# Second expert stage with its second product turned round in three rounded terms

**Profiler page.** The page is one execution under the profiler, slowest core; times in us unless marked ns, Lnnn a source line. Parts: engine busy times, 40 slices in busy tenths (PEclk is TensorE's granted clock), DMA queues, the critical chain, the costliest instruction groups (busy, mean ns, idle before and its releaser), DMA issues. The chain is left out here.

```text
span 1118.6 us, 20695 instructions
## 1 busy us (share of the span) xinstructions
PE 1068.2 (95%) x7118; PEld 840.8 (75%) x7118; DVE 786.7 (70%) x1917; ACT 567.5 (51%) x990; POOL 600.9 (54%) x507
## 2 busy tenths in 40 slices
PE   8999999999999998989998999989999989999997
PEld 6667777777777765745666899877999976769897
DVE  7566777867778677759995899967899875831112
ACT  3577777677777654514444433245444433552431
POOL 5375777767777646436776143466666644521110
PEclk9899999999999999989999999989999999999999
DMA  6135123211232000022200233182545401001110
GB/s 144 45 90 153 45 46 86 44 44 44 44 87 45 1 1 1 1 68 64 68 24 1 72 87 94 37 179 68 127 102 130 112 2 57 1 1 38 39 38 19
DMA packets 116141, 65.69 MB, mean 59 GB/s; under 512 B 91386, under 2 KB 111204, under 8 KB 116068
## 3 DMA queue, kind: packets, MB, share of 16 engines
q1 hardware_dynamic: 116068, 64.75, 24.2%
HBM read 63.99 MB, written 0.52 MB: 58 GB/s over the span
## 5 line engine op out<-in xcount | busy, mean ns | idle before, releaser
L486 POOL TENSOR_TENSOR l_probs_low<-l_probs,l_probs_high 128x512 fp32r<-128x512 f32 x96 | 128.7, 1340 | 128.4 <-ACT l_probs L437 128.3
L436 ACT ACTIVATE l_probs_high<-ps 128x512 fp32r<-128x512 f32 (+1 forms) x208 | 124.7, 600 | 85.7 <-PE ps L312 84.3
L2620 DVE SCALAR_TENSOR_TENSOR X<-ps,gates,X 128x128 f32<-128x128 f32 x328 | 88.5, 342 | 107.1 <-PE ps L2491 106.8
L559 DVE TENSOR_REDUCE l_mx<-ps 128x1 fp32r<-128x1602 f32 x60 | 109.5, 1825 | 62.4 <-PE ps L275 62.4
L2548 ACT ACTIVATE e_hid<-ps,e_b 128x1024 f32<-128x1024 f32 x68 | 75.8, 1116 | 117.0 <-PE ps L2481 117.0
L587 DVE TENSOR_TENSOR l_probs_low<-l_probs,l_probs_high 128x512 fp32r<-128x512 f32 (+1 forms) x112 | 119.0, 1067 | 17.0 <-ACT l_probs L437 16.7
L2491 PEld LDWEIGHTS ps<-e_w,e_hid 128*128 128x128 f32 x1088 | 125.4, 192 | 5.4 <-ACT e_hid L2548 1.9
L2491 PE MATMUL ps<-e_w,e_hid 128*128 128x128 f32 x1088 | 127.1, 276 | 1.3 <-ACT e_hid L2548 1.3
L437 ACT ACTIVATE l_probs<-ps 128x512 f32<-128x512 f32 (+1 forms) x208 | 123.9, 595 | 0.0
L310 PE MATMUL ps<-l_u_high,l_ctxT_high 97*128 97x512 f32 (+1 forms) x208 | 90.0, 433 | 1.3 <-issue 0.8
L2411 POOL CAST e_w_high<-e_w 128x128 fp32r<-128x128 f32 (+1 forms) x41 | 14.8, 360 | 140.9 <-issue 83.7
(11 more groups left out here) (379 smaller groups left out, 2486.2 us busy)
## 6 DMA issues: line engine op xcount, KB each, us to landing
l_ctxT<-in_ctxT SPq DMA_DIRECT2D x32, 600.4 KB, 4.9
ctx_nat<-in_ctx SPq DMA_DIRECT2D x16, 576.0 KB
l_ctx<-in_ctx SPq DMA_DIRECT2D x16, 576.0 KB
wide_context<-in_ctx SPq DMA_DIRECT2D x9, 576.0 KB
e_w<-in_w SPq DMA_DIRECT2D x18, 256.0 KB, 3.1
e_w<-in_w SPq DMA_DIRECT2D x64, 64.0 KB, 2.0
e_context<-in_ctx SPq DMA_DIRECT2D x7, 576.0 KB
X<-in_x SPq DMA_DIRECT2D x1, 512.0 KB, 4.0
```

Of the source, the lines that this page charges most:

```text
L436: nc.scalar.activation(ph[0:r, s, :], score, ACT.Exp).then_inc(probs_high, 1)
L486: return nc.gpsimd.tensor_tensor(out, x, high, ALU.subtract)
L559: nc.vector.tensor_reduce(mx[:, b, r:r + 1], ps[:, MAXB:MAXB + 4, :].rearrange("p c n -> p (c n)")[:, 0:CTX + 1], axis=AX.X, op=ALU.max).t ...
L2620: V.scalar_tensor_tensor(out=m.X[:, tile, :], in0=ps[:, bank + tile // 4, (tile % 4) * P:(tile % 4 + 1) * P], scalar=m.gates[:, tile, e:e ...
```

**Old kernel.**

| | before |
|---|---|
| median of 3 runs | 1118.32 us |
| the profiled execution: its own time | 1120.38 us |
| its span on the core | 1118.6 us |
| TensorE busy, of the span | 1068.2 us (95%) |
| VectorE busy | 786.7 us (70%) |
| GpSimd busy | 600.9 us (54%) |
| ScalarE busy | 567.5 us (51%) |
| chain that ended last, most of it | TensorE 11%, of which the second product's line (2491) 6% |

**Task.**

```python
gates = top2(sigmoid(x @ router_w.T)); gates /= gates.sum(-1) + 1e-6     # 8 per row, 6 of them zero
for e in range(8):
    X += gates[:, e] * (relu(x @ ew1[e] + eb1[e]) @ ew2[e] + eb2[e])
X += relu(x @ sw1 + sb1) @ sw2 + sb2                                     # shared, no gate
```

**Patch.** The second expert stage gets a function of its own. There the second product is turned round: the weights of the expert stand still and the hidden values stream, 512 rows at a time, so that its sum has the output columns on the partitions; it is made in three rounded terms, for which GpSimd splits the weights, ScalarE writes the hidden values twice (rounded, and in full) and VectorE subtracts the two. A row's gate now lies along the free axis, so TensorE spreads each expert's gates over all partitions with a product (two matmuls), which takes a turn among the two PSUM pairs of the first product, and ScalarE copies it out. VectorE multiplies the sum by it and GpSimd adds up the experts; at the end TensorE turns the sum back. In the first expert stage the first seven tiles are routed, rounded and split in the stage before. The prologue of the second context attention normalises the queries in two halves of four tiles, and issues the first scores ahead of some products of the second batch's keys.

```diff
                 output(PAIRS - 1)
-                keep_busy(nc, m, 5, 10)
-                norm.copied.wait(pe, 1)
+                norm.copied.wait(pe, 2)
+                ahead.route(pe, m.wr0, range(norm.SPLIT))
+                keep_busy(nc, m, 5, 4)
                 norm.turn(pe, 2, 2)
                 keep_busy(nc, m, 5, 6)
 
+                ahead.round_rows(act, 0, norm.SPLIT * P)
                 norm.copy(act, 2, 2)
                 norm.copied.wait(act, 3)
+                early = slice(0, norm.SPLIT)
+                nc.vector.tensor_tensor(m.X[:, early], m.X[:, early], m.AO[:, early], ALU.add)
+                ahead.rest_of_rows(dve, 0, norm.SPLIT * P, 1)
...
+                def latents(lo, hi):
+                    for t in range(lo, hi):
+                        ins = nc.tensor.matmul(ps[:, t // 2, (t % 2) * 2 * P:(t % 2 + 1) * 2 * P],
+                                               m.xT[:, t * P:(t + 1) * P], m.wlkv1[:], start=True, stop=True)
+                    return ins
+
+                def turn_queries(half):
+                    pe.wait_ge(q_ready, half + 1)
+                    for t in range(4 * half, 4 * half + 4):
+                        ins = nc.tensor.transpose(ps[:, 6 + half, (t % 4) * P:(t % 4 + 1) * P], qn[:, t, :], m.ident[:])
+                    ins.then_inc(q_made, 1)
                 pe.wait_ge(buffers_set, 3)
                 for p in range(4):
                     keys(pe, 0, p)
                 pe.wait_ge(w_copied, 8)
-                for t in range(PAIRS):
-                    ins = nc.tensor.matmul(ps[:, t // 2, (t % 2) * 2 * P:(t % 2 + 1) * 2 * P], m.xT[:, t * P:(t + 1) * P],
-                                           m.wlkv1[:], start=True, stop=True)
-                ins.then_inc(q_made, 1)
-                for t in range(PAIRS):
-                    pe.wait_ge(q_ready, 1)
-                    ins = nc.tensor.transpose(ps[:, 6 + t // 4, (t % 4) * P:(t % 4 + 1) * P], qn[:, t, :], m.ident[:])
-                    if t % 4 == 3:
-                        ins.then_inc(q_made, 1)
+                latents(0, 2)
+                turn_queries(0)
+                latents(2, PAIRS).then_inc(q_made, 1)
+                pe.wait_ge(qbd_ready, 1)
+                pe.wait_ge(q_squared, 3)
+                queries_through_keys(pe, 0, (0,))
+                turn_queries(1)
+                queries_through_keys(pe, 0, (1,))
                 for p in range(2):
-                    keys(pe, 1, p)
-                pe.wait_ge(qbd_ready, 4)
-                queries_through_keys(pe, 0)
-                for p in range(2, 4):
                     keys(pe, 1, p)
                 pe.wait_ge(u_copied, 2)
                 pe.wait_ge(vlat_ready, 2)
                 EARLY = 4
...
+                act.wait_ge(buffers_set, 5)
+                place(0, 3)
+                act.wait_ge(q_made, 4)
                 latents = ps[:, 0:4, :].rearrange("p c (t v d) -> p (c t) v d", t=2, v=2)
-                act.wait_ge(q_summed, 1)
+                act.wait_ge(q_summed, 2)
                 A.activation(sq, latents[:, :, 0, :], ACT.Square).then_inc(q_squared, 1)
-                act.wait_ge(buffers_set, 5)
-                for half in range(2):
-                    act.wait_ge(q_made, half + 3)
-                    A.activation(qbd[64:P, 8 * half:8 * half + 8, 1, :],
-                                 ps[64:P, 6 + half, :].rearrange("p (b i) -> p b i", i=S), ACT.Identity, scale=gain_col[64:P]
-                                 ).then_inc(qbd_ready, 1)
-                act.wait_ge(buffers_set, 6)
-                A.copy(vlat[:, :, 0:P], latents[:, :, 1, :]).then_inc(vlat_ready, 2)
-                for p in range(2):
-                    square_keys(act, 1, p)
                 act.wait_ge(buffers_set, 9)
                 copy_u(act, 0)
-                for p in range(2, 4):
+                A.copy(vlat[:, :, 0:P], latents[:, :, 1, :]).then_inc(vlat_ready, 2)
+                copy_u_of_latents(act, 0)
+                place(1, 5)
+                for p in range(4):
                     square_keys(act, 1, p)
                 for c in range(1, 4):
                     copy_u(act, c)
+                    copy_u_of_latents(act, c)
...
+    def route(self, pe, wr, tiles):
+        E = wr.shape[1]
+        for t in tiles:
+            ins = self.nc.tensor.matmul(self.m.ps[:, 4, 32 * t:32 * t + E], self.m.xT[:, t * P:(t + 1) * P], wr[:],
+                                        start=True, stop=True)
+        return ins
+
+    def round_rows(self, act, lo, hi):
+        self.nc.scalar.copy(self.xh[:, lo:hi], self.m.xT[:, lo:hi]).then_inc(self.xh_ready.sem, 1)
+
+    def rest_of_rows(self, dve, lo, hi, step):
+        self.xh_ready.wait(dve, step)
+        self.nc.vector.tensor_tensor(self.xl[:, lo:hi], self.m.xT[:, lo:hi], self.xh[:, lo:hi], ALU.subtract
+                                     ).then_inc(self.xl_ready.sem, 1)
...
+                fl.route(pe, wr, range(first, PAIRS)).then_inc(made.sem, 1)
                 pe.sem_inc(down_made.sem, 2)
 
-                xh_ready.wait(pe, 1)
-                xl_ready.wait(pe, 1)
+                xh_ready.wait(pe, pieces)
+                xl_ready.wait(pe, pieces)
...
+def wide_experts_stage(nc, m, name, n_experts, E, top, wr, b2, fl):
...
+        hid, hidh, hidl = sb("hid", [P, 2, ROWS]), sb("hid_high", [P, CH, ROWS], F32R), sb("hid_low", [P, CH, ROWS], F32R)
+        w2h, w2l = (sb(n, [P, SLOTS, CH, D], F32R) for n in ("w2_high", "w2_low"))
+        spread, part, acc = sb("spread", [P, 2, ROWS]), sb("part", [P, 2, ROWS]), sb("acc", [P, ROWS])
...
+        uses = [(0, c) for c in range(CH)]
+        for e in range(n_experts):
+            for c in range(CH):
+                if e + 1 < n_experts:
+                    uses.append((e + 1, c))
+                if c == 1 and e < E:
+                    uses.append((e, "gates"))
+        use_of = {what: n for n, what in enumerate(uses)}
...
+                def up(e, c):
+                    n, i = use_of[e, c], e % SLOTS
+                    if c == 0:
+                        weights_split.wait(pe, 2 * e + 2)
+                    if n >= 2:
+                        h_ready.wait(pe, 2 * (n - 1))
+                    for half in range(2):
+                        out = ps[:, 2 * (n % 2) + half, :]
+                        w, x = slice(c * P, (c + 1) * P), slice(half * BANK, (half + 1) * BANK)
+                        nc.tensor.matmul(out, w1h[:, i, w], xh[:, x], start=True, stop=False)
+                        nc.tensor.matmul(out, w1h[:, i, w], xl[:, x], start=False, stop=False)
+                        ins = nc.tensor.matmul(out, w1l[:, i, w], xh[:, x], start=False, stop=True)
+                    ins.then_inc(up_made.sem, 1)
+
+                def down(e, c):
+                    i = e % SLOTS
+                    low_ready.wait(pe, CH * e + c + 1)
+                    if c == 0:
+                        second_split.wait(pe, 2 * e + 2)
+                        if e >= 2:
+                            weighted.wait(pe, e - 1)
+                    for half in range(2):
+                        out, x = ps[:, 4 + 2 * (e % 2) + half, :], slice(half * BANK, (half + 1) * BANK)
+                        nc.tensor.matmul(out, w2h[:, i, c, :], hidh[:, c, x], start=c == 0, stop=False)
+                        nc.tensor.matmul(out, w2h[:, i, c, :], hidl[:, c, x], start=False, stop=False)
+                        ins = nc.tensor.matmul(out, w2l[:, i, c, :], hidh[:, c, x], start=False, stop=c == CH - 1)
+                    ins.then_inc(down_made.sem, 1)
+
+                def spread_gates(e):
+                    n = use_of[e, "gates"]
+                    gates_low.wait(pe, 1)
+                    h_ready.wait(pe, 2 * (n - 1))
+                    for half in range(2):
+                        ins = nc.tensor.matmul(ps[:, 2 * (n % 2) + half, :], select[:, e, :],
+                                               gsplit[:, half * BANK:(half + 1) * BANK], start=True, stop=True)
+                    ins.then_inc(up_made.sem, 1)
+
+                up(0, 0)
+                up(0, 1)
+                less_ready.wait(pe, 1)
+                up(0, 2)
+                up(0, 3)
+                gates_ready.wait(pe, 1)
+                for t in range(PAIRS):
+                    ins = nc.tensor.transpose(ps[0:E + 1, 6 + t // 4, (t % 4) * P:(t % 4 + 1) * P],
+                                              m.gates[:, t, 0:E + 1], m.ident[:])
+                ins.then_inc(turned.sem, 1)
+                for e in range(n_experts):
+                    for c in range(CH):
+                        if e + 1 < n_experts:
+                            up(e + 1, c)
+                        if e == 1 and c == 0:
+                            gT_ready.wait(pe, 2)
+                        down(e, c)
+                        if c == 1 and e < E:
+                            spread_gates(e)
+                for half in range(2):
```

(153 more changed lines are left out.)

128 lines of the change are left out of this document (111 added, 17 removed).

**Estimate beforehand.** TensorE was taken to bound the second expert stage: 8 us more there, about 2 for its first expert, less about 2 (head) and 1 (prologue), +7 us in all. Forecast 1125 us, 8 times in 10 between 1111 and 1138 us; slower: 0.74.

**After the run.** Slower: a run takes 1.6% more time than it did.

The changed kernel takes 1135.94 us in the median of four runs (1134.84 to 1136.78), the kernel before 1117.55 us beside it: a ratio of 1.0156, 95% interval 1.0139 to 1.0173. That is 17.4 us more (0.0156 x 1117.55); the two medians taken alone lie 18.4 us apart, which is inside the interval. A longer time was forecast, but longer by only 6.7 us.

The account below looks back on a forecast made before the run.

Parts of the forecast that it names:

- the body: Second expert stage: 123.4 us against 115.5 us before, 8 us more, as TensorE waits for ScalarE's two passes.
- the first expert: Second expert stage: the first expert's hidden values wait for the router on VectorE, adding about 2 us.
- the head of the first expert stage: It routes one tile late instead of eight, giving back about 2 us.
- the prologue: Second context attention: counted as giving back 1 us, since its longest stop, 4.0 us, is on a tile left alone.
- the mechanism of the body: Second expert stage: one buffer and the gates' turn make TensorE wait for two ScalarE passes; an iteration becomes 14.0 us.
- Sum: +7 us: Whole kernel: 8 us for the second expert stage, about 2 for its first expert, less about 2 and 1 given back.
- what is given back: Head of the first expert stage, about 2 us, and prologue of the second context attention, 1 us, subtracted from the loss.
- The way to the other side: Second expert stage: ScalarE's two passes hide behind TensorE, the stage takes 107 us and the kernel 1107 us; no own chance.
- a way up: Lower clock behind each TensorE stop, matmuls at 0.42 instead of 0.23 us, pushing the kernel towards 1138 us; no own chance.

**Why the prediction was right in direction and too small.**

**What the prediction said.** It counted 8 us more for the body of the second expert stage, because TensorE would stop in every gated expert until ScalarE had read a chunk twice; 2 us more for the first expert; 3 us less from the head of the first expert stage and the prologue of the second context attention; 7 us more in all, 1125 us. The kernel came out at 1135.94 us, 17.4 us more. The range, 1111 to 1138 us, held it; the sum did not. That the range held it is partly luck: its upper end stood for lower clocks behind TensorE's stops, and half of the loss has another cause.

**Right: the mechanism of the body.** TensorE stops 1.61 us behind each product that spreads the gates, until ScalarE's second pass over the hidden values is over; ScalarE starts late because it may overwrite a chunk's rounded values only when the second product, issued behind the next expert's first product, has read them. The iteration was put at 14.0 us and measured 13.47 us without a spell at the lower clock. Its stop and the gates' product came out as forecast, 2.6 us (13.47 less 8 x 1.36); the eight products, first and second for four chunks, were put at 1.43 us each and took 1.36. The order of issue is the cause, and that is shown: with the second product issued ahead of the next expert's first product, nothing else changed, an iteration takes 12.07 us and the kernel 1121.93 us, 1.42 points less.

That the whole body came so near, 125.9 us against the forecast 125.4 (123.4 and 2), is partly luck. Iterations shorter by half a microsecond were made up by two spells of matmuls at the lower clock, 2.9 us that were not in the sum, and by the first expert, which took 9.5 us up to the next one's first product (992.15 to 1001.65) where 7.7 had been counted. The figure for before was low, 115.5 us against 118.1 us, since it left out the turn of the gates (0.8 us) and a spell of matmuls at the lower clock. So the forecast 10 us were 7.8 us.

**Wrong: the end was not in the sum.** "Sum: +7 us" has no term for what follows the last second product. There the change replaces eight gated additions on VectorE by a chain: the last weighting on VectorE, GpSimd's addition, the shared expert's addition on VectorE, sixteen fp32 products of which fifteen come behind the wait, and the last addition. Before, 3.6 us passed from the last second product to the last addition, after it 12.4 us. This term of 8.8 us is what the prediction missed, and it is half of the measured loss. With the bias products moved ahead of the wait, into PSUM banks of their own, the kernel takes 1129.63 us, 0.59 points or 6.6 us less than the changed kernel, and the end 5.6 us. The code of the end stood in the diff, and its products could have been counted from there. Their price would still have been short: eight bias products took 2.05 us in the kernel before, so fifteen come to 3.9 us (an estimate from that row), and mixed with the turns they took 9.2 us.

**Too large: what is given back.** The head of the first expert stage and the prologue were credited with 3 us. Alone, with the second expert stage as it was, they give a ratio of 0.9991 (0.9970 to 1.0012), 1.0 us in its middle, and that interval does not rule out 3 us. The traces put it at 0.5 to 1.1 us, against one trace of the kernel before: the head gives 1.4 to 1.5 us in six traces of seven where 2 were counted, and the prologue nothing where 1 was counted. The prologue's first scores come 1 us earlier and its first maximum no earlier at all, as work that TensorE does earlier in a stretch in which it hardly waits is only exchanged for other work.

**The way to the other side did not come.** If ScalarE's passes hid behind TensorE, the kernel was to take 1107 us. They did not, and even without the gates' products the kernel takes 1135.18 us; TensorE then waits 12.9 us for weights that GpSimd splits too late, and no longer for ScalarE. The lower clock was named as a way up; it came after some of the stops only (two spells in the body) and again in the end.

**The main cause, outright.** The second product is cheaper, four times 1.36 us per expert against 7.1 us before, but the order of issue costs more than it saves: in every gated expert ScalarE may start on a chunk only one product late, and at the end the bias products stand behind the last wait, mixed with the turns. With both put in another order and all else as in the changed kernel, the time is 1116.29 us, a ratio of 0.9980 (0.9967 to 0.9993) to the kernel before: the loss of 1.56% is gone.

**What to carry to other kernels.**

When a stage is rebuilt, price its last steps as carefully as its loop: list what must happen after the last large product, in order of issue, and move whatever waits for nothing ahead of the wait. In a loop over buffers with one copy, issue the work that frees a buffer before the work that wants to refill it; here swapping two calls was worth 14 us of the body. When one wait is taken away, look at once for the chain right behind it: the stop that goes may only uncover the next.

**What the runs showed of the hardware.**

**Mixed small products are slow.** A run of sixteen matmul instructions of one shape, eight fp32 products with 9 rows of weights or eight with 128, takes 2.05 us, 0.26 us per product. When products with 9 and with 128 rows alternate, one takes 0.41 us at the full clock, and 0.72 us at the lower one. The two also add to the same PSUM columns there, so whether the alternation of weights or the adding makes the difference was not tried.

**VectorE waits behind GpSimd.** One subtraction of VectorE takes 1.23 us, but 3.20 us when GpSimd's addition has started just before it; it ends 1.07 us after that addition does (1109.05 to 1110.12). This comes six times in the stage, and all six subtractions of 3.17 to 3.20 us start 0.3 us behind such an addition. VectorE and GpSimd in the changed kernel:

```profile
1104.21 1.23 DVE L2919 TENSOR_TENSOR e_hid_low<-e_hid,e_hid_high 128x1024 fp32r<-128x1024 f32 x1 [1.50 <-ACT e_hid L2873]
...
1106.65 2.40 POOL L2846 TENSOR_TENSOR e_acc<-e_acc,e_part 128x1024 f32<-128x1024 f32 x1 [5.35 <-DVE e_part L2927]
...
1106.92 3.20 DVE L2919 TENSOR_TENSOR e_hid_low<-e_hid,e_hid_high 128x1024 fp32r<-128x1024 f32 x1 [0.36 <-ACT e_hid L2873]
```

The Trainium skill states this in "SBUF — State Buffer", section "Who interferes with whom": a VectorE instruction with two inputs in SBUF contends with a GpSimd instruction that reads SBUF; the ports that they share are an exclusive lock, and the order of issue decides which of the two waits. By that rule the subtraction waits, and the trace agrees. It cost no time here, since TensorE shows no wait for a subtraction, but the mean subtraction is 1.64 us.

**The clock.** Back to back, a matmul of 512 columns follows the last one in 0.227 us at a granted clock of 1.00 and in 0.427 us at 0.50, of the two levels 2.4 and 1.2 GHz. The Trainium skill has 215.7 and 426.7 ns for it in "TensorE: Matmul & The Clock Gate", section "Wait — 56ns, not 53.3ns?"; the trace agrees at the lower level and is 11 ns slower at the higher. In the changed kernel the fall to 0.50 came behind two of the eight stops of 1.5 to 1.6 us in the body and behind the stop of 2.0 us in the end, and not behind the other six; one more fall, in the first expert, came about 1 us after a stop of 0.7 us.
